# Light attention: the second run of 64x64 score products of each half moves ahead of the half's full-array products

## The diff under test

On TensorE the second pair's turned scores and plain scores of each half stand right behind the values, ahead of q projection and transpose (before: behind them). All full-array products of the half stand behind both runs of scores. ScalarE's exponentials and VectorE's row maxima are moved to match: in each half VectorE takes the second maximum ahead of the copy of q (before: behind it), and the scaling of z stands ahead of the router's steps. No instruction is added or removed.

```diff
--- before.py
+++ after.py
@@ -1966,6 +1966,11 @@
                 if behind:
                     values(b - 1, 1, 0)
                     values(b - 1, 1, 1)
+                if now:
+                    turned_scores(b, 1)
+                if ahead:
+                    scores(b + 1, 1)
+
                 if b == 0:
                     turn_group(3)
                     route_scores()
@@ -1973,11 +1978,7 @@
                     project_qk("q23", b + 1)
                 if now:
                     turn_tops(b, 1)
-
-                if now:
-                    turned_scores(b, 1)
                 if ahead:
-                    scores(b + 1, 1)
                     project_qk("k23", b + 1)
                 if ahead2:
                     turn_z(b + 2)
@@ -1999,17 +2000,17 @@
                         pe.wait_ge(S["s"], S["nth"] + 1)
                     values(b, 0, 0)
                     values(b, 0, 1)
+                if now:
+                    turned_scores(b, 3)
+                if ahead:
+                    scores(b + 1, 3)
+
                 if ahead2:
                     project_qk("q01", b + 2)
                 if ahead:
                     turn_tops(b + 1, 0)
                 if b < 0:
                     turn_group(1)
-
-                if now:
-                    turned_scores(b, 3)
-                if ahead:
-                    scores(b + 1, 3)
                 if ahead2:
                     project_qk("k01", b + 2)
                 if behind:
@@ -2268,14 +2269,14 @@
                     route(4 * b + 0)
                 if behind:
                     inverse_sums(b - 1, 1)
+                if now:
+                    exponentials(b, 1)
+                    route(4 * b + 1)
+
                 if b == 0:
                     copy_group(3)
                 if now:
                     copy_tops(b, 1)
-
-                if now:
-                    exponentials(b, 1)
-                    route(4 * b + 1)
                 if ahead:
                     copy_k("k23", b + 1)
                 if ahead2:
@@ -2290,14 +2291,13 @@
                     route(4 * b + 2)
                 if now:
                     inverse_sums(b, 0)
+                    exponentials(b, 3)
+                    route(4 * b + 3)
+
                 if ahead:
                     copy_tops(b + 1, 0)
                 if b < 0:
                     copy_group(1)
-
-                if now:
-                    exponentials(b, 3)
-                    route(4 * b + 3)
                 if ahead2:
                     copy_k("k01", b + 2)
                 if ahead:
@@ -2682,23 +2682,23 @@
                 now, ahead, ahead2, behind = 0 <= b < B, b + 1 < B, b + 2 < B, b >= 1
                 if ahead:
                     top(b + 1, 0)
+                if ahead2:
+                    scale_z(b + 2)
                 if now:
                     route(4 * b)
                 if behind:
                     normalised(b - 1, 1, 0)
                     normalised(b - 1, 1, 1)
                 if ahead:
+                    top(b + 1, 1)
+
+                if ahead:
                     copy_q("q23", b + 1)
-
-                if ahead2:
-                    scale_z(b + 2)
                 if b == B:
                     copy_cols()
                     weights_of_hot()
                     pick(first, 0)
                     pick(first + 1, 1)
-                if ahead:
-                    top(b + 1, 1)
                 if now:
                     route(4 * b + 1)
                 if b < 0:
@@ -2710,13 +2710,13 @@
                     route(4 * b + 2)
                     normalised(b, 0, 0)
                     normalised(b, 0, 1)
+                if ahead:
+                    top(b + 1, 3)
+
                 if ahead2:
                     copy_q("q01", b + 2)
                 if b < 0:
                     normalise_group(3)
-
-                if ahead:
-                    top(b + 1, 3)
                 if now:
                     route(4 * b + 3)
                 if behind:
```

## The computation

```python
def local_attn(x, Wqkv, Wout):
    q, k, v = jnp.split(x @ Wqkv.T, 3, axis=-1)
    ...
    ke, ve = (expand(k), expand(v))      # the window before, its own and the one behind
    sim = jnp.einsum('bhnid,bhnjd->bhnij', q, ke) * SCALE
    ...
    attn = jax.nn.softmax(sim, axis=-1)
    o = jnp.einsum('bhnij,bhnjd->bhnid', attn, ve)
    o = o.transpose(0, 2, 3, 1, 4).reshape(b, n, H * DH)
    return o @ Wout.T
```

## Baseline

| | |
|---|---|
| time, median of 3 | 844.33 us |
| span of the profiled execution | 839.7 us |
| own time of the profiled execution | 839.7 us from first to last instruction; no other time is recorded for it |
| TensorE matmuls busy over the span | 748.8 us, 89% |
| VectorE busy over the span | 584.1 us, 70% |
| ScalarE busy over the span | 400.8 us, 48% |
| TensorE busy from 700 to 720 us | 20.00 of 20.00 us |
| VectorE busy from 700 to 720 us | 13.95 us |
| ScalarE busy from 700 to 720 us | 9.23 us |
| granted TensorE clock from 700 to 720 us | 1.00 |
| one 128x128 f32 weight load of the q and k projections | 193 ns |
| TensorE idle before the 256 matmuls of the q and k projections (L1819) | 0.7 us in sum |

### Its profile

How to read it: one execution, slowest core, us unless ns; L and a number is a source line. 1 busy time by engine, 2 the same in 40 slices (tenths; PEclk the granted TensorE clock), 3 DMA queues, 4 the chain that set the end, 5 groups by cost and what they waited for, 6 DMA issues and landing times.

```text
span 839.7 us, 21926 instructions
## 1 busy us (share of the span) xinstructions
PE 748.8 (89%) x8578; PEld 522.5 (62%) x8578; DVE 584.1 (70%) x1648; ACT 400.8 (48%) x998; POOL 194.6 (23%) x392
## 2 busy tenths in 40 slices
PE   1759999995769999998999788999999999998997
PEld 1535555552646777776787355555566777777885
DVE  5847778776864777687566766768765777776663
ACT  2534454542524544543554266667744444443443
POOL 6103454332110100000237145551200010000000
PEclk9969999997889999999999799999999999999998
DMA  6000000000000000000005303233000000000000
GB/s 234 0 1 1 1 1 2 1 1 1 1 1 2 3 3 3 2 3 2 2 11 137 81 22 96 78 96 96 4 2 2 3 2 3 2 2 2 14 14 26
DMA packets 13764, 20.06 MB, mean 24 GB/s; under 512 B 1504, under 2 KB 12128, under 8 KB 12256
## 3 DMA queue, kind: packets, MB, share of 16 engines
q1 hardware_dynamic: 13520, 18.48, 7.5%
q10 hardware_dynamic: 144, 0.20, 0.1%
HBM read 14.35 MB, written 4.19 MB: 22 GB/s over the span
## 4 chain that ended last, share of the span: by engine, by line
PE 77%; DVE 11%; issue 5%; ACT 4%; POOL 1%; DMA 1%; DVEq 0%; SPq 0%; ACTq 0%; POOLq 0%
PE bank L1819 8%; PE bank L1899 7%; PE bank L1885 5%; PE bank L1862 4%; PE bank L1925 3%; PE bank L1826 3%; PE bank L1148 3%; PE bank L1191 3%; PE bank L623 3%; PE bank L1176 2%; PE bank L2105 2%; PE bank L2057 2%; PE bank L2044 2%; PE bank L635 2%; PE bank L2052 2%
## 5 line engine op out<-in xcount | busy, mean ns | idle before, releaser
L1560 DVE TENSOR_REDUCE arena<-bank 128x2 f32<-128x512 f32 x128 | 84.9, 688 | 31.7 <-PE bank L1148 30.2
L2480 DVE TENSOR_REDUCE arena<-bank 128x4 f32<-128x768 f32 x64 | 61.4, 959 | 58.1 <-PE bank L1862 50.1
L1332 ACT ACTIVATE arena<-bank 128x512 f32<-128x512 f32 x128 | 74.6, 593 | 39.8 <-PE bank L1176 39.3
L1819 PE MATMUL bank<-arena,w_sb 128*128 128x256 f32 x256 | 73.5, 412 | 0.7 <-ACT arena L2185 0.7
L2397 POOL TENSOR_TENSOR arena<-arena,c_sb 128x8 bf16<-128x8 f32 x32 | 8.8, 276 | 268.8 <-issue 231.1
L2228 ACT ACTIVATE arena<-bank 128x768 f32<-128x768 f32 x64 | 51.9, 811 | 25.4 <-PE bank L1891 25.4
L1819 PEld LDWEIGHTS bank<-arena,w_sb 128*128 128x128 f32 x256 | 44.6, 193 | 19.4 <-issue 14.3
L1885 PE MATMUL bank<-arena 64*64 64x192 f32 (+1 forms) x1024 | 54.9, 309 | 0.0
L1148 PE MATMUL bank<-arena 72*128 72x256 bf16 x256 | 51.6, 285 | 2.9 <-DVE arena L1560 2.8
L1885 PEld LDWEIGHTS bank<-arena 64*64 64x64 f32 x1024 | 35.1, 132 | 25.5 <-issue 22.2
L1176 PE MATMUL bank<-arena 128*128 128x256 bf16 x256 | 49.6, 276 | 0.2
(11 more groups left out here) (312 smaller groups left out, 1746.9 us busy)
## 6 DMA issues: line engine op xcount, KB each, us to landing
arena<-q_dram SPq DMA_DIRECT2D x24, 192.0 KB
arena<-k_dram SPq DMA_DIRECT2D x24, 192.0 KB
w_sb<-w_dram SPq DMA_DIRECT2D x2, 1538.5 KB, 10.3
q_dram<-arena SPq DMA_DIRECT2D x24, 64.0 KB, 2.8
k_dram<-arena SPq DMA_DIRECT2D x24, 64.0 KB, 2.0
x<-x_dram SPq DMA_DIRECT2D x4, 256.0 KB, 4.6
out_dram<-x SPq DMA_DIRECT2D x4, 256.0 KB, 2.3
arena<-arena SPq DMA_DIRECT2D x32, 4.0 KB
```

Of the source, the lines that this page charges most:

```text
L1332: act.activation(a_pT[:, u % (2 * GROUP), :, :].rearrange("p k t -> p (k t)"), bank[2 + u % 2][:, :], ACT.Exp).then_inc(S["p"], 1)
L1560: dve.tensor_reduce(a_mx[:, i % 2, :, u % GROUP], bank[s % 2][:, :].rearrange("p (h k) -> p h k", h=HALVES), AX_X, ALU.max, negate=True).t ...
L1819: ins = pe.matmul(to[:, j * T:(j + 1) * T], w_sb[:, at:at + P], S["light_memory"].zT[b % 2][:], start=True, stop=True)
L2480: dve.tensor_reduce(S["light_memory"].mx[:, s, :, :, i].rearrange("p h j -> p j h"), two_banks(0)[:, :, 0:SPAN].rearrange("p j (h k) -> p ...
```

## Expected

The prediction took TensorE to bound the kernel in the light attention, without slack. Waits for the copy of q, 18 x 0.91 + 8 x 1.4 = 27.6 us, less 3 us of saved shape switches, gave +24.6 us: 869 us, range 857 to 877 us.

## Timing with the edit

The edit cost 2.8% of the run time.

The changed kernel takes 867.86 us (median of four runs, 866.02 to 871.94) against 844.18 us for the kernel before on the same chip: a ratio of 1.028, 95% interval 1.0255 to 1.0313. That is 23.7 us more; the interval allows 21.5 to 26.4 us. The profiled execution of the changed kernel took 869.1 us, with a span of 867.3 us, which is 27.6 us above the span of before (839.7 us).

A forecast was written before the change was run, and what follows sets the result against it.

The forecast's parts named there:

- The other way that the prediction named: q's copy is out of the way in time, or the wait swallows other groups' losses; 28 x 0.1 us saved: 841 us.
- The wait and its place: Light attention: TensorE waits to start k until VectorE has copied q from the shared bank, 13 halves per stage, 26 in all.
- The wait of the ordinary half: In 18 halves TensorE asks for k 1.18 us after q starts, k starts at 2.09 us: 0.91 us idle each.
- The wait where VectorE is late: In 8 halves, with four router steps beside q23, the maximum precedes the copy of q: TensorE idles 1.4 us each.
- hand-over: Between the end of q's copy and k's start, counted with an exposed weight load of 0.19 us; k at 2.09 us earliest.
- The saved change of array shape: One switch of array shape fewer on TensorE in each of 28 halves, estimated at 0.1 us each: 3 us saved.
- the sum: Over 26 halves: 18 x 0.91 + 8 x 1.4 = 27.6 us of waits, less 3 us for switches: +24.6 us.

## Review

### Why the prediction was right

The main cause of the 23.7 us is TensorE's wait for VectorE to copy q out of the PSUM bank that k needs. Before, 64x64 scores stood between the projections of q and k in each half of a batch and filled that time; the change moved them away and left only two transposes. With the scores left where the change put them and the output projection (0.89 us) moved between transposes and k, the kernel took 846.1 us instead of 867.9 us, and the wait of the q and k projections for that copy went from 19.8 us to 2.9 us. With only the plain scores put back between them, and VectorE in its old order, it took 850.4 us; VectorE's old order alone gave 867.3 us. The other way that the prediction named, a copy that is out of the way in time (841 us), did not occur in any of the 26 halves. Point by point:

- **The wait and its place** (k waits for the copy of q in 26 halves, 13 in each stage): as forecast. The trace shows 26 waits of 0.67 to 0.89 us, all before a k projection, all ended by the copy, and a 27th of 0.23 us ahead of the first batch.
- **The wait of the ordinary half** was put at 0.91 us of idle time, with k 2.09 us after q. Measured: 1.91 us after q, in 16 halves, each with 0.67 us of recorded idle time and 0.74 us longer than before. The way of q into PSUM (1.13 us) and the copy (0.67 to 0.69 us) were as forecast, but k starts 0.06 us after the copy. To their 1.80 us the forecast had added 0.29 us, a weight load of 0.19 us and a hand-over of 0.10 us that no row had shown; the trace has 0.11 us.
- **The wait where VectorE is late** was put at 1.4 us in 8 halves. Measured: 0.85 to 0.89 us of idle time in 10 halves, in the one shown k 2.14 us after q and a growth of 0.96 us. k was expected 2.55 us after q; about 0.18 us of that miss of 0.41 us are the hand-over again. The rest is that instructions of VectorE follow each other faster than their durations: 0.94 us for the maximum, but 0.86 us to the next start. With VectorE back in its old order all 26 halves waited about 0.67 us, and the kernel took 867.3 us, no different within the scatter: being late was the small part.
- **The saved change of array shape** was put at 0.1 us each, 3 us in all. The traces bear the size out behind the transposes: the transposes take 0.21 us when 64x64 products follow and 0.11 us when full-array products do. But in these 26 halves it cannot be collected, as k starts when the copy ends, however early TensorE asks; taking these 3 us off the waits was a mistake of the sum. The growth of a half, 0.74 or 0.96 us, has it inside already.
- **Not foreseen**: in the round ahead of the first batch of the first stage two runs of plain scores became neighbours, and the second waits for the maximum of the first, 1.07 and 1.08 us. With that round in the old order the kernel took 865.4 us, 2.5 us less, which the scatter of the runs does not resolve; in the traces the stretch is 3.0 us shorter, part of it by the clock. In the first batch of each stage two runs of turned scores became neighbours too, and the second waits 0.36 us for ScalarE, a growth of 0.46 us per stage.

The sum had 27.6 us of waits less 3 us, 24.6 us. The runs show 21.4 us in the 26 halves, with the shape changes inside, 0.9 us in the first batches, and up to 3.0 us ahead of the first batch: 25.3 us at most, for 23.7 us measured (21.5 to 26.4 us). So the mechanism was right, but that 869 us is so close to 867.9 us is partly luck, because terms were off in opposite ways: waits less shape changes were 3.2 us too large (24.6 against 21.4 us), and up to 3.9 us in and ahead of the first batches were missing.

The Trainium skill, "TensorEngine Tiling (Array Packing)", Key Properties, says that changing the tiling mode drains TensorE. The 0.11 and 0.21 us behind the transposes agree with it, and so do 0.74 and 0.85 us behind turned scores. Behind the values the two orders differ in no price: they take 1.41 us from start to next start with q behind them (703.10 to 704.51, before) and with 64x64 scores behind them (726.51 to 727.92, after). Both are changes of shape, so what such a change costs there is not shown.

That k must wait at all follows from the bank. The Trainium skill, "PSUM — Partial Sum Buffer", "PSUM bank collisions raise a hardware error", has the rule to guard PSUM by semaphore for each bank and quadrant. No run here shows a collision; the trace shows only the price of keeping the rule, 0.67 to 0.89 us for each k.

### What to carry to other kernels

When two results share a PSUM bank, count how long TensorE is busy from the start of the first one's products to the start of the second one's: it must be at least the first result's way into PSUM plus its copy and the hand-over, here 1.91 us, of which q itself and the two transposes fill 1.08 us. Here moving the filler away cost more than the shape change that it saved, 0.74 us against 0.1 us. If the filler must go, put another one in its place that neither bank nor copy holds back; here the output projection did that. And look at the rounds in which a loop is not yet full: where some groups are skipped, others become neighbours that wait for each other.

### What the runs showed of the hardware

- The matmul that waits for VectorE starts 0.06 us after the end that releases it, and its first weight load is recorded at the same time as the matmul, 741.26 us; no separate 0.19 us for the load appears in the records. TensorE's weight loads in the changed kernel:

```profile
739.34 0.73 PEld L1819 LDWEIGHTS bank<-arena,w_sb 128*128 128x128 f32 x4 [0.17 <-issue]
740.10 0.31 PEld L1835 LDWEIGHTS bank<-arena 128*128 128x128 bf16 x2
741.26 0.73 PEld L1819 LDWEIGHTS bank<-arena,w_sb 128*128 128x128 f32 x4 [0.85 <-DVE arena L2472]
```

- A change of array shape costs about 0.1 us behind transposes (0.21 against 0.11 us) and behind turned scores (0.85 against 0.74 us). Behind the values a change to 128x128 and one to 64x64 gave the same 1.41 us; values without a change behind them stand in no trace here.
